# Product-key layer: scatter matmuls and expert-table matmuls issued in turn on TensorE

## The chip, the cores and the metric

The kernel runs on one core of a Trainium2 chip. The metric is the device time of one execution in microseconds. Several executions are timed and the median is taken; one more execution is recorded by the hardware profiler, and all rows below come from that one. Engines: PE is TensorE (PEld its weight loads), DVE VectorE, ACT ScalarE, POOL GpSimd, SP the engine that issues most DMAs.

## The reference

Four layers are applied in turn to x of shape (4, 1024, 256), each to a layer-normed input and added to it: a cross attention with 77 context rows, a product-key expert layer, a second cross attention with rotary embedding, and a routed expert layer. The change is in the second, cut here to what matters:

```python
xn = rmsnorm(x, norm_w)
q = (xn @ w_q.T).reshape(b, t, H, 2, DK)               # H = 8 heads
sim1 = einsum('bthd,hkd->bthk', q[..., 0, :], keys[:, :, 0, :])   # 64 keys
sim2 = einsum('bthd,hkd->bthk', q[..., 1, :], keys[:, :, 1, :])
s1, i1 = top_k(sim1, 8); s2, i2 = top_k(sim2, 8)
fs, pk = top_k(all pairs s1 + s2, 8)                    # 8 of 64 per head
fi = the expert numbers i1 * 64 + i2 of those pairs     # of 4096 experts
hidden = gelu(einsum('btd,bthkd->bthk', xn, expert_down[fi])) * relu(fs)
out = einsum('bthk,bthkd->btd', hidden, expert_up[fi])
```

## The kernel before

Instead of gathering rows for every token, the product-key layer (`product_key_experts`) multiplies all tokens by the whole table of 4096 experts and masks the result. The 4096 tokens are 16 pairs of 128-token tiles; a step handles one pair m, in two buffers (p = m % 2). Each engine runs its own program of steps, written out by hand, and they meet in semaphores only. Steps 0, 1, 14 and 15 stand alone; steps 2 to 13 are a hardware loop of two steps per turn, so a jump follows steps 3, 5, 7, 9 and 11.

PE's `step(m)` has eight chunks (`NG`), and then the outputs. A chunk k has:

- two groups of scatter matmuls (`weights`, line 824) for pair m. A group is 8 token places (`TB`) by 2 parts: 16 matmuls with a 128x128 fp16 one-hot matrix as weights (`rows`) and 64 moving columns (`cols`). It builds in PSUM (`ps_w`, two buffers, written with a step of 8 fp32 words) the score that each expert has for each token. It waits for `one_hot` (DVE has expanded the chunk) and for `weighted` of two groups earlier (the PSUM buffer is free).
- two groups of expert-table matmuls (`hidden`, line 809) for the next pair m + 1: 12 matmuls of 256 columns each, three fp16 products that stand for one fp32 product, into `ps_h` (two buffers). It waits for `hid_ready` of two groups earlier.
- three similarity matmuls of 512 columns (`similarities`, line 793) for pair m + 1.

After the chunks come four transposes (`turn`, line 780) for pair m + 2, and `outputs(m)`: 128 fp32 matmuls of `hid` by the up table (line 834), which wait until all 16 groups are `weighted`. After 106 of them stand the four transposes of `selections(m + 1)` (line 846), which wait for `sel` from DVE; 22 output matmuls follow.

DVE's `step(m)`: `norm` (line 977), `expand(m, 0)`, and then for each k `expand(m, k + 1)` (lines 1063, 1065, 1070: the one-hot operands of a chunk, double-buffered) followed by `weigh(m, k)` (line 1081: `hid` times `ps_w`, one instruction per group, released by `w_ready`). After `weigh(m, 6)` stands `finish(m - 1)` (lines 1091 to 1102: residual sum and its statistics), in the place of the expansion that the last chunk no longer needs. After `weigh(m, 7)` comes `winners(m + 1)` (lines 995 to 1045): the top-8 searches over both tiles of the next pair, whose last instruction writes `sel`; then `split` (line 1122).

ACT's `step(m)`: GELU of each of the 16 `hidden` groups (line 917), the copies of the similarities, and, after `selections`, the copy of the transposed table `selT` (line 924), which `expand` of the next step waits for. SP loads and stores one pair per step (256 KB each).

Of the kernel before, what the change touches and what calls it, by code (L numbers as in the profile page):

```python
# [22 lines left out]
DC = D // P  # L23
# [577 lines left out]
PARTS = 2  # L601
# [5 lines left out]
TB = 8  # L607
# [23 lines left out]
def product_key_experts(nc, x_in, x_out, mv, pk, up_d, ident_d, identh_d, iota8_d, iota_d):  # L631
# [12 lines left out]
    with ExitStack() as ctx:  # L644
        def sb(name, shape, dt=F32):
            return ctx.enter_context(nc.sbuf_tensor("pe_" + name, shape, dt))

        def sem(name):
            return ctx.enter_context(nc.semaphore("pe_" + name))

        def ps(name, shape, dt=F32):
            return ctx.enter_context(nc.psum_tensor("pe_" + name, shape, dt))
# [4 lines left out]
        NG = P // TG  # L657
        BPG = NB // NG
        HG = NF // 2

        down_hi, down_lo = sb("down_hi", [P, DC, NF, P], F16), sb("down_lo", [P, DC, NF, P], F16)
# [4 lines left out]
        x_hi, x_lo = sb("x_hi", [P, 2, DC, T2], F16), sb("x_lo", [P, 2, DC, T2], F16)  # L666
# [29 lines left out]
        rows = sb("rows", [P, 2, TG, P], F16)  # L696
        eq = sb("eq", [P, TG, 2 * NF], F16)
        cols = sb("cols", [P, 2, PARTS, TG, 2 * NF], F16)
        xr, xo = sb("xr", [P, 2, D]), sb("xo", [P, 2, D])
        st, ag = sb("st", [P, 2, 6]), sb("ag", [P, 2, 2])  # L700
        ps_h, ps_w, ps_o = ps("ps_h", [P, 2, 2, T2]), ps("ps_w", [P, 2, 2 * NF, TB]), ps("ps_o", [P, 2, D])
# [12 lines left out]
        h_ready, hid_ready, one_hot, eq_ready, w_ready, weighted = (sem(n) for n in (  # L714
            "h_ready", "hid_ready", "one_hot", "eq_ready", "w_ready", "weighted"))
# [43 lines left out]
        @block.tensor  # L759
        def _(pe):  # L760
            pe.wait_ge(pk.keys_loaded, 48)
            for c in range(DC):
                if c:
                    pe.wait_ge(fold_copied, c)
                for s in range(NS):
                    last = pe.matmul(ps_s[:, s // PH, (s % PH) * NKEYS:(s % PH + 1) * NKEYS],
                                     wq[:, s, c * P:(c + 1) * P], kT[:, s, :], start=True, stop=True)
                last.then_inc(fold_ready, 1)
            pe.wait_ge(consts, 16 * 4)

            def turn(m):

                pe.wait_ge(y_ready, m + 1)
                if not (isinstance(m, int) and m < 2):
                    pe.wait_ge(selT_copied, m - 1)
                elif m == 1:
                    pe.wait_ge(xT_ready, 1)
                for q in range(2):
                    for c in range(DC):
                        last = pe.transpose(ps_t[:, c, q * P:(q + 1) * P], y[:, q, c * P:(c + 1) * P], ident[:])  # L780
                last.then_inc(yT_ready, 1)

            def similarities(m, p, q, quarter):

                i = m * 2 + q
                if quarter == 0:
                    if isinstance(i, int) and i == 0:
                        pe.wait_ge(fold_split, 1)
                    else:
                        pe.wait_ge(sim_ready, i)  # L790
                g, k = divmod(quarter, DC)
                for n, (x_part, w_part) in enumerate(((x_hi, fold_hi), (x_lo, fold_hi), (x_hi, fold_lo))):
                    last = pe.matmul(ps_s[:, g, :], x_part[:, p, k, q * P:(q + 1) * P], w_part[:, k, g * BANK:(g + 1) * BANK],
                                     start=(k == 0 and n == 0), stop=(k == DC - 1 and n == 2))
                if quarter == 3:
                    last.then_inc(s_ready, 1)

            def hidden(m, p, g):

                if g == 0:  # L800
                    pe.wait_ge(x_split, m + 1)
                n = m * HG + g
                if not (isinstance(n, int) and n < 2):
                    pe.wait_ge(hid_ready, n - 1)
                for j in range(2):
                    f = 2 * g + j
                    for c in range(DC):
                        for n, (w_part, x_part) in enumerate(((down_hi, x_hi), (down_hi, x_lo), (down_lo, x_hi))):
                            last = pe.matmul(ps_h[:, g % 2, j, :], w_part[:, c, f, :], x_part[:, p, c, :],  # L809
                                             start=(c == 0 and n == 0), stop=(c == DC - 1 and n == 2))  # L810
                last.then_inc(h_ready, 1)

            def weights(m, g):

                n = m * NB + g
                if g % BPG == 0:
                    pe.wait_ge(one_hot, m * NG + g // BPG + 1)
                if not (isinstance(n, int) and n < 2):
                    pe.wait_ge(weighted, n - 1)
                buf = (g // BPG) % 2  # L820
                for t in range(TB):
                    at = (g % BPG) * TB + t
                    for k in range(PARTS):
                        last = pe.matmul(ps_w[:, g % 2, :, t], rows[:, buf, at, :], cols[:, buf, k, at, :],  # L824
                                         start=(k == 0), stop=(k == PARTS - 1))
                last.then_inc(w_ready, 1)

            def outputs(m, p, between=None):
                pe.wait_ge(weighted, (m + 1) * NB)
                if not (isinstance(m, int) and m == 0):  # L830
                    pe.wait_ge(summed, m * 2)
                for q in range(2):
                    for f in range(NF):
                        last = pe.matmul(ps_o[:, q, :], hid[:, p, f, q * P:(q + 1) * P], up[:, f, :],  # L834
                                         start=(f == 0), stop=(f == NF - 1))
                        if between and q == 1 and f == NF - 12:
                            between()
                last.then_inc(out_ready, 1)

            def selections(m):  # L840

                pe.wait_ge(sel_ready, m + 1)

                pe.wait_ge(xT_ready, m + 2 if not (isinstance(m, int) and m == PAIRS - 1) else PAIRS)
                for k in range(SEL):
                    last = pe.transpose(ps_sel[:, k, :], sel[:, k].rearrange("p q k -> p (q k)"), identh[:])  # L846
                last.then_inc(selT_ready, 1)

            def step(m, p, turns=True):

                for k in range(NG):
                    for b in range(BPG):
                        weights(m, k * BPG + b)
                    for g in range(k * HG // NG, (k + 1) * HG // NG):
                        hidden(m + 1, 1 - p, g)
                    similarities(m + 1, 1 - p, k * 2 // NG, k % 4)
                if turns:
                    turn(m + 2)
                outputs(m, p, between=lambda: selections(m + 1))

            turn(0)

            pe.wait_ge(limit, 4)
            for k in range(2):
                last = pe.transpose(ps_o[0:1, 0, k * P:(k + 1) * P], peaks[:, k:k + 1], ident[:])
            last.then_inc(most_ready, 1)
            pe.wait_ge(limit, 5)
            pe.matmul(ps_o[:, 1, 0:2], one_row[:], most[:], start=True, stop=True).then_inc(most_ready, 1)
            pe.wait_ge(x_split, 1)
            for q in range(2):  # L870
                for quarter in range(4):
                    similarities(0, 0, q, quarter)
            turn(1)
            pe.wait_ge(down_split, 1)
            for g in range(HG):
                hidden(0, 0, g)
            selections(0)
            pe.wait_ge(up_loaded, 16)
            step(0, 0)
            step(1, 1)  # L880
            with pe.Fori(1, PAIRS // 2 - 1) as mm:
                for p in range(2):
                    step(mm * 2 + p, p)
            step(PAIRS - 2, 0, turns=False)
            for g in range(NB):
                weights(PAIRS - 1, g)
            outputs(PAIRS - 1, 1)
# [694 lines left out]
```

## Time and profile before

| | |
|---|---|
| median of 3 runs | 2003.34 us (2002.65 to 2003.77) |
| profiled execution | 2007.74 us, span 2005.9 us |
| granted TensorE clock, mean | 0.940 |
| PE busy | 1803.1 us, 90% of the span, 13836 matmuls |
| weight loads (PEld) busy | 1553.0 us, 77% |
| DVE busy | 1518.4 us, 76% |
| ACT busy | 528.7 us, 26% |
| product-key steps 0 to 14 | from 374 us to 1420 us of the span |

Times within the span are counted from its start. Busy is the time in which at least one instruction of the engine is on record; the end of a matmul's record is modelled, and matmuls overlap, so the distance between the starts of two matmuls says how long one holds PE. A row of a timeline has start, length, engine, line, operation, operands and count; in brackets stands how long the engine was idle before it and what released it. "issue" is time in which the engine waited for nothing that the profile shows.

### The profile page before, as it was taken

What the parts mean: (1) busy time and instruction counts of PE and PEld (TensorE: products, weight loads), DVE (VectorE), ACT (ScalarE), POOL (GpSimd) and SP (SyncE); (2) the same over time, 40 slices, a digit from 0 to 9 for tenths busy, and PEclk for the clock granted to TensorE, in tenths of its full rate; (3) what the DMA queues carried; (4) which work ended last, traced back from release to release, by engine and by line L of the source; (5) the groups of instructions that cost most, each with busy time, mean ns of one, the idle gap of its engine ahead of it and who ended that gap; (6) DMA issues with size and microseconds to landing.
All of it is one profiled execution on the core that took longest, in us unless ns stands there. A gap on an engine that the chain in (4) does not pass through costs nothing. (4 is left out here: it accounts for less than half of the span.)

```text
span 2005.9 us, 39931 instructions
## 1 busy us (share of the span) xinstructions
PE 1803.1 (90%) x13836; PEld 1553.0 (77%) x13836; DVE 1518.4 (76%) x5071; ACT 528.7 (26%) x916; POOL 137.6 (7%) x182
## 2 busy tenths in 40 slices
PE   3999986899999999999999999999776499998676
PEld 2888874788888888888888888888655388887644
DVE  5677767988898898888888888988834378885433
ACT  1444434312212211221222122112002144443121
POOL 2000000000000000000000000000021011110534
PEclk7999996999999999999999999999988699998588
DMA  8111112000000000000000000000027711110131
GB/s 274 45 52 47 52 38 108 7 2 17 17 1 18 17 1 18 17 17 2 17 17 2 17 17 18 1 12 12 11 60 71 165 52 52 49 52 22 67 106 53
DMA packets 64525, 81.37 MB, mean 41 GB/s; under 512 B 15835, under 2 KB 57765, under 8 KB 63606
## 3 DMA queue, kind: packets, MB, share of 16 engines
q1 hardware_dynamic: 52502, 58.27, 11.1%
q0 software_dynamic: 7712, 16.88, 2.8%
q10 hardware_dynamic: 4160, 4.19, 0.7%
q8 instruction: 96, 1.57, 0.3%
q14 instruction: 55, 0.45, 0.1%
HBM read 59.05 MB, written 25.30 MB: 42 GB/s over the span
## 5 line engine op out<-in xcount | busy, mean ns | idle before, releaser
L834 PE MATMUL pe_ps_o<-pe_up,pb_hid 128*128 128x256 f32 x2048 | 449.7, 381 | 1.9 <-DVE pb_hid L1081 1.9
L834 PEld LDWEIGHTS pe_ps_o<-pe_up,pb_hid 128*128 128x128 f32 x2048 | 388.0, 191 | 54.0 <-DVE pb_hid L1081 2.1
L917 ACT ACTIVATE pb_hid<-pe_ps_h,pe_back 128x512 f32<-128x512 f32 x256 | 175.8, 687 | 500.8 <-PE pe_ps_h L809 500.8
L824 PEld LDWEIGHTS pe_ps_w<-pe_cols,pe_rows 128*128 128x128 f16 x4096 | 242.1, 124 | 54.7 <-issue 15.0
L809 PE MATMUL pe_ps_h<-pe_x_hi,pe_down_hi 128*128 128x256 f16 x1024 | 282.6, 276 | 1.1 <-ACT pb_hid L917 1.1
L809 PE MATMUL pe_ps_h<-pe_x_lo,pe_down_hi 128*128 128x256 f16 x1024 | 279.2, 273 | 0.0
L809 PE MATMUL pe_ps_h<-pe_x_hi,pe_down_lo 128*128 128x256 f16 x1024 | 279.1, 273 | 0.0
L824 PE MATMUL pe_ps_w<-pe_cols,pe_rows 128*128 128x64 f16 x4096 | 253.6, 248 | 25.1 <-DVE pe_cols L1070 12.9
L1081 DVE TENSOR_TENSOR pb_hid<-pb_hid,pe_ps_w 128x512 f32<-128x512 f32 x256 | 172.2, 684 | 73.1 <-PE pe_ps_w L824 72.7
L354 PEld LDWEIGHTS a_ps_v<-a_vals_bd,a_pT 128*128 128x128 f32 x1280 | 187.4, 192 | 31.3 <-issue 3.3
L354 PE MATMUL a_ps_v<-a_vals_bd,a_pT 128*128 (+1 forms) x1280 | 192.4, 282 | 0.2
L330 PE MATMUL a_ps_s<-a_keys_bd,a_qT 128*128 (+1 forms) x512 | 179.6, 433 | 3.1 <-DVE a_pr L541 2.7
L539 DVE TENSOR_REDUCE a_mx<-a_ps_s 128x4 f32<-128x308 f32 x256 | 121.4, 474 | 77.6 <-PE a_ps_s L330 75.9
L1070 DVE TENSOR_TENSOR pe_cols<-pe_eq,pe_selT 128x1024 f16<-128x1024 f16 x256 | 164.4, 682 | 0.0
L430 ACT ACTIVATE a_pr<-a_pr 128x616 f32<-128x616 f32 x128 | 91.8, 717 | 257.2 <-DVE a_pr L541 257.2
L1065 DVE TENSOR_TENSOR pe_rows<-pe_selT,pe_iota 128x2048 f16<-128x2048 f16 x128 | 155.8, 1217 | 0.0
L541 DVE TENSOR_TENSOR a_pr<-a_ps_s,a_mx 128x308 f32<-128x308 f32 x256 | 122.4, 478 | 8.8
L809 PEld LDWEIGHTS pe_ps_h<-pe_x_hi,pe_down_hi 128*128 128x128 f16 x1024 | 103.5, 101 | 11.6 <-ACT pb_hid L917 1.4
L809 PEld LDWEIGHTS pe_ps_h<-pe_x_lo,pe_down_hi 128*128 128x128 f16 x1024 | 103.5, 101 | 10.2
L809 PEld LDWEIGHTS pe_ps_h<-pe_x_hi,pe_down_lo 128*128 128x128 f16 x1024 | 100.2, 98 | 11.7
L425 ACT ACTIVATE a_pT<-a_ps_t 128x384 f32<-128x384 f32 (+1 forms) x256 | 102.4, 426 | 21.4 <-PE a_ps_t L340 21.3
L924 ACT ACTIVATE pe_selT<-pe_ps_t 128x1024 f16<-128x1024 f16 x16 | 16.4, 1023 | 329.3 <-PE pe_ps_t L846 329.3
(210 smaller groups left out, 2378.2 us busy)
## 6 DMA issues: line engine op xcount, KB each, us to landing
slots_d<-in_blank SPq DMA_DIRECT2D x1, 4160.0 KB, 69.8
re_taken<-slots_d SPq DMA_DIRECT2D x8, 520.0 KB, 7.1
a_x_all<-in_x ACTq DMA_DIRECT2D x4, 1024.0 KB, 14.5
a_xr<-in_x SPq DMA_DIRECT2D x32, 128.0 KB, 2.1
a_xa<-in_x POOLq DMA_DIRECT2D x32, 128.0 KB, 2.3
pb_hid<-in_down SPq DMA_DIRECT2D x1, 4096.0 KB, 18.6
x<-a_xo SPq DMA_DIRECT2D x32, 128.0 KB, 1.7
pe_x<-x SPq DMA_DIRECT2D x16, 256.0 KB, 3.0
```

The costliest lines, as they stand in the source:

```text
L330: pe.matmul(bank, qT[:, p, k // 2, :], keys_bd[:, k // 2, j // TPB, (k % 2) * GRP:(k % 2 + 1) * GRP, :], start=(mask is None), stop=True). ...
L354: last = pe.matmul(ps_v[:, u * VW:(u + 1) * VW], pT[:, k % 2, c - GROUPS[k % 2], :], vals_bd[:, i // TPB, u * UC + c, :], start=(c == 0), ...
L425: act.activation(pT[:, k % 2, 0:n], ps_t[:, k % 2, 0:n], ACT.Copy).then_inc(pT_copied, 1)
L539: dve.tensor_reduce(mx[:, p, k], s, AX.X, ALU.max).then_inc(max_ready, 1)
L541: dve.tensor_tensor(to, s, mx[:, p, k].unsqueeze(2).broadcast_to([P, GRP, SK]), ALU.subtract).then_inc(sub_ready, 1)
L809: last = pe.matmul(ps_h[:, g % 2, j, :], w_part[:, c, f, :], x_part[:, p, c, :], start=(c == 0 and n == 0), stop=(c == DC - 1 and n == 2))
L824: last = pe.matmul(ps_w[:, g % 2, :, t], rows[:, buf, at, :], cols[:, buf, k, at, :], start=(k == 0), stop=(k == PARTS - 1))
L834: last = pe.matmul(ps_o[:, q, :], hid[:, p, f, q * P:(q + 1) * P], up[:, f, :], start=(f == 0), stop=(f == NF - 1))
L917: act.activation(hid[:, p, 2 * g:2 * g + 2, :], ps_h[:, g % 2], ACT.Gelu, scale=back[:, 0:1]).then_inc(hid_ready, 1)
L1065: dve.tensor_tensor(rows[:, buf].rearrange("p t (a b) -> p t a b", b=2), selT[:, 0, at].unsqueeze(2).broadcast_to(wide), iota[:].unsqueeze ...
L1070: last = dve.tensor_tensor(cols[:, buf, part].rearrange("p t (a b) -> p t a b", b=2), halves, selT[:, 2 + part, at].unsqueeze(2).broadcast ...
L1081: dve.tensor_tensor(v, v, ps_w[:, g % 2].rearrange("p (q f) t -> p q f t", q=2), ALU.mult).then_inc(weighted, 1)
```

## The change

PE's program for a step is reordered within each chunk; nothing else is touched. Where a chunk had two groups of scatter matmuls followed by two groups of expert-table matmuls, it now has two mixed groups (`weights_and_hidden`). A mixed group takes one scatter matmul, one expert-table matmul, and so on for 12 of each, and then the last four scatter matmuls. The waits of both kinds stand at the head of the mixed group; `h_ready` is given by the twelfth expert-table matmul, `w_ready` by the sixteenth scatter matmul at the end of the group. The plain `hidden` and `weights` stay for the groups of pair 0 ahead of step 0 and for step 15. The instructions and their operands are the same.

```diff
-            def hidden(m, p, g):
+            def hidden_free(m, g):
 
                 if g == 0:
                     pe.wait_ge(x_split, m + 1)
                 n = m * HG + g
                 if not (isinstance(n, int) and n < 2):
                     pe.wait_ge(hid_ready, n - 1)
-                for j in range(2):
-                    f = 2 * g + j
-                    for c in range(DC):
-                        for n, (w_part, x_part) in enumerate(((down_hi, x_hi), (down_hi, x_lo), (down_lo, x_hi))):
-                            last = pe.matmul(ps_h[:, g % 2, j, :], w_part[:, c, f, :], x_part[:, p, c, :],
-                                             start=(c == 0 and n == 0), stop=(c == DC - 1 and n == 2))
+
+            def hidden_product(p, g, at):
+
+                j, c, n = at // (3 * DC), at // 3 % DC, at % 3
+                w_part, x_part = ((down_hi, x_hi), (down_hi, x_lo), (down_lo, x_hi))[n]
+                return pe.matmul(ps_h[:, g % 2, j, :], w_part[:, c, 2 * g + j, :], x_part[:, p, c, :],
+                                 start=(c == 0 and n == 0), stop=(c == DC - 1 and n == 2))
+
+            def hidden(m, p, g):
+
+                hidden_free(m, g)
+                for at in range(6 * DC):
+                    last = hidden_product(p, g, at)
                 last.then_inc(h_ready, 1)
 
-            def weights(m, g):
+            def weight(g, t, k):
+
+                buf, at = (g // BPG) % 2, (g % BPG) * TB + t
+                return pe.matmul(ps_w[:, g % 2, :, t], rows[:, buf, at, :], cols[:, buf, k, at, :],
+                                 start=(k == 0), stop=(k == PARTS - 1))
+
+            def weights_free(m, g):
 
                 n = m * NB + g
                 if g % BPG == 0:
                     pe.wait_ge(one_hot, m * NG + g // BPG + 1)
                 if not (isinstance(n, int) and n < 2):
                     pe.wait_ge(weighted, n - 1)
-                buf = (g // BPG) % 2
+
+            def weights(m, g):
+
+                weights_free(m, g)
                 for t in range(TB):
-                    at = (g % BPG) * TB + t
                     for k in range(PARTS):
-                        last = pe.matmul(ps_w[:, g % 2, :, t], rows[:, buf, at, :], cols[:, buf, k, at, :],
-                                         start=(k == 0), stop=(k == PARTS - 1))
+                        last = weight(g, t, k)
+                last.then_inc(w_ready, 1)
+
+            def weights_and_hidden(m, p, g):
+
+                weights_free(m, g)
+                hidden_free(m + 1, g)
+                for t in range(TB):
+                    last = weight(g, t, 0)
+                    if t < TB - 2:
+                        hidden_product(1 - p, g, 2 * t)
+                    last = weight(g, t, 1)
+                    if t < TB - 2:
+                        last_hidden = hidden_product(1 - p, g, 2 * t + 1)
+                        if t == TB - 3:
+                            last_hidden.then_inc(h_ready, 1)
                 last.then_inc(w_ready, 1)
...
             def step(m, p, turns=True):
 
                 for k in range(NG):
-                    for b in range(BPG):
-                        weights(m, k * BPG + b)
-                    for g in range(k * HG // NG, (k + 1) * HG // NG):
-                        hidden(m + 1, 1 - p, g)
+                    for g in range(k * BPG, (k + 1) * BPG):
+                        weights_and_hidden(m, p, g)
                     similarities(m + 1, 1 - p, k * 2 // NG, k % 4)
                 if turns:
                     turn(m + 2)
```

## Rows read from the trace of the kernel before

**Rows 1.** Timeline of PE, one chunk from 938.10, and a later chunk's start.
```profile
938.10 1.95 PE L824 MATMUL pe_ps_w<-pe_cols,pe_rows 128*128 128x64 f16 x32
...
942.50 0.38 PE L793 MATMUL pe_ps_s<-pe_fold_hi,pe_x_hi 128*128 128x512 f16 x1
...
943.15 1.95 PE L824 MATMUL pe_ps_w<-pe_cols,pe_rows 128*128 128x64 f16 x32
...
963.37 1.95 PE L824 MATMUL pe_ps_w<-pe_cols,pe_rows 128*128 128x64 f16 x32
```

**Rows 2.** Timeline of DVE, the last two chunks of that step.
```profile
960.90 0.68 DVE L1063 TENSOR_TENSOR pe_eq<-pe_selT,pe_iota 128x1024 f16<-128x1024 f16 x1
...
964.46 0.69 DVE L1081 TENSOR_TENSOR pb_hid<-pb_hid,pe_ps_w 128x512 f32<-128x512 f32 x1 [0.54 <-PE pe_ps_w L824]
...
965.96 0.87 DVE L1091 SCALAR_TENSOR_TENSOR pe_xo<-pe_ps_o,pe_w_unit,pe_xr 128x256 f32<-128x256 f32 x2
...
969.51 0.69 DVE L1081 TENSOR_TENSOR pb_hid<-pb_hid,pe_ps_w 128x512 f32<-128x512 f32 x1 [1.18 <-PE pe_ps_w L824]
970.41 0.69 DVE L1081 TENSOR_TENSOR pb_hid<-pb_hid,pe_ps_w 128x512 f32<-128x512 f32 x1 [0.21 <-PE pe_ps_w L824]
971.01 2.11 DVE L995 MAX8 pe_top<-pe_sim 128x8 f32<-128x64 f32 x16
```

**Rows 3.** Waits, 373 to 1420 us: us in total, times, longest.
```profile
PE pe_ps_w L824 <- DVE pe_cols L1070: 12.9, 6, 4.3
...
PEld pe_ps_t L846 <- DVE pe_sel L1045: 6.7, 15, 0.6
```

**Rows 4.** Timelines of PE and DVE around the selections, two steps.
```profile
925.59 0.30 DVE L1045 TENSOR_SCALAR pe_sel<-pe_col 128x64 f16<-128x64 f32 x2
...
925.95 0.40 PE L846 MATMUL pe_ps_t<-pe_identh,pe_sel 128*128 128x128 f16 x4
...
968.42 1.95 PE L824 MATMUL pe_ps_w<-pe_cols,pe_rows 128*128 128x64 f16 x32
...
973.91 23.04 PE L834 MATMUL pe_ps_o<-pe_up,pb_hid 128*128 128x256 f32 x106
...
996.83 0.30 DVE L1045 TENSOR_SCALAR pe_sel<-pe_col 128x64 f16<-128x64 f32 x2
...
997.18 0.40 PE L846 MATMUL pe_ps_t<-pe_identh,pe_sel 128*128 128x128 f16 x4 [0.22 <-DVE pe_sel L1045]
```

**Rows 5.** Close-ups 938.09 to 938.11, 938.12 to 938.13, and 939.79 to 940.00.
```profile
938.10 0.22 PE L824 MATMUL pe_ps_w<-pe_cols,pe_rows 128*128 128x64 f16 x1
...
938.10 0.28 PE L824 MATMUL pe_ps_w<-pe_cols,pe_rows 128*128 128x64 f16 x2
...
939.86 0.30 PE L809 MATMUL pe_ps_h<-pe_x_hi,pe_down_hi 128*128 128x256 f16 x1
939.86 0.12 PEld L809 LDWEIGHTS pe_ps_h<-pe_x_lo,pe_down_hi 128*128 128x128 f16 x1
939.99 0.27 PE L809 MATMUL pe_ps_h<-pe_x_lo,pe_down_hi 128*128 128x256 f16 x1
```

**Rows 6.** Windows: length, PE busy (count), granted clock, DMA; timeline of PE after waits.
```profile
930.00:934.00 4.00, 2.11 (x24) 1.00 0.01 4
...
370.70:377.50 6.80, 3.73 (x34) 0.50 0.14 40
...
1432.20:1439.00 6.80, 5.20 (x49) 4.70 (x46) 6.80 (x11) 0.00 (x0) 0.00 (x0) 0.50 0.00 0
1452.70:1456.10 3.40, 3.40 (x10) 2.69 (x9) 0.00 (x0) 0.00 (x0) 0.00 (x0) 0.50 0.00 0
...
373.77 2.50 PE L824 MATMUL pe_ps_w<-pe_cols,pe_rows 128*128 128x64 f16 x22 [4.27 <-DVE pe_cols L1070]
...
933.03 1.96 PE L824 MATMUL pe_ps_w<-pe_cols,pe_rows 128*128 128x64 f16 x32 [1.89 <-DVE pe_cols L1070]
...
1431.17 2.66 PE L824 MATMUL pe_ps_w<-pe_cols,pe_rows 128*128 128x64 f16 x32 [2.19 <-DVE pb_hid L1081]
```

## The prediction

> **What bounds the kernel now.** I began with the page. It has PE busy for nine tenths of the span and DVE for three quarters (the table above), so either could set the end; shares of a whole span do not say which wait decides in the stage that the diff touches. That stage is the product-key layer, whose steps fill 374 to 1420 us. Call a scatter matmul (line 824, 64 columns) W, an expert-table matmul (line 809, 256 columns) H, a similarity matmul (line 793, 512 columns) S.
>
> Next the timeline of PE over one chunk [rows 1]: 32 W from 938.10 to 939.86, where the first H starts [rows 5] (1.76 us, 55 ns each), 24 H up to 942.50 (2.64 us, some 109 ns each), 3 S up to 943.15. A chunk takes 5.05 us with no gap; the one from 963.37 to 968.42 is as long [rows 1, 4]. So inside the eight chunks PE is the bound. DVE needs 3.0 us for one expansion (960.90 to 963.92, where the idle time ahead of the weighing at 964.46 begins) and 0.60 for each of two weighings, some 4.2 us, and idles 0.54 and 0.21 us before them, waiting for W [rows 2].
>
> Then the list of waits over the stage [rows 3]. PE has only two kinds of wait on DVE, and both come outside the chunks: the selections of line 846 on `sel` (6.7 us in 15 times, counted at its weight loads) and the first W of a step on `cols`. That names the second bound. I followed it on the two timelines [rows 2, 4]. The last weighing of a step starts at 970.41, 1.99 us after the last chunk began at 968.42. `winners` follows at once (971.01) and ends with `sel` at 997.13. PE has by then run S, the turn and 106 output matmuls, begun at 973.91 at 216 ns each, and would be at the selections at 996.83; it goes on at 997.18. In the step before, `sel` ended at 925.89 and the selections ran at 925.95 [rows 4]. So PE and DVE reach the selections together, DVE up to 0.35 us later. There is no slack at this place: what starts `winners` later stops PE by as much. From the selections the table copy, `expand` and the next step's W follow, so a delay there goes into the next step in full.
>
> **What the change does to PE.** It adds and removes no instruction in the 15 steps with both kinds; it reorders 32 W and 24 H of each chunk. The question is whether a W beside an H costs less than its 55 ns. The close-up of the two switches answers it [rows 5]. Each H load starts with the matmul ahead of it (939.86 with 939.86, 939.99 with 939.99), so one load is ahead, no more. After S, whose 216 ns cover the load of the first W, the second W is already there by 938.13, at most 0.03 us behind the first at 938.10, yet its record ends 0.06 later: a W streams for about 28 ns, and the second, begun at once, stands another 28 ns until its weights are in. The rest of the 55 ns is the next load. At the other switch the first H is recorded with 0.30 instead of 0.27 and holds PE for 0.13 (939.86 to 939.99) instead of 0.11: it waits 28 ns for its weights, which could begin loading only when the last W had its own. So the cost of a switch is the longer of the streaming matmul and the next load: W then H 56, H then W 109, W then W 56, H then H 109. In turn: 28 + 137 = 165 ns a pair; in blocks: 56 + 109 = 165. The W loads were never the part that could hide, since the H load after each W takes their place behind the same 28 ns. I cost the reordering at nothing, with bounds from both sides: 28 ns saved on each of 24 W per chunk (0.67 us) and 28 ns lost on each (the 0.13 us of that first H on top of a full 55). The value is near neither end, because both observed switches fit the one rule.
>
> The Trainium skill, in "TensorE: Matmul & The Clock Gate", section "Step-by-step: what each phase is for", says that PE's queue can pull weight loads ahead of matmuls in flight when they go to the background weight buffer. If that reached two loads ahead, each W in a pair would cost 28 ns and the sum would be that of rival A. The trace shows one load ahead.
>
> **What it does to DVE's chain.** In blocks the last W of a step's last chunk comes 1.70 us after the chunk begins. In turn all 24 H but none of S stand ahead of it: 2.64 us more (less some 0.01 where the switches fall). The last weighing therefore starts 4.62 us into the chunk instead of 1.99: 2.63 us late. Nothing else holds it: the weighing before it is released 2.2 us into the chunk, and `finish` (965.96 to 968.33, 2.4 us [rows 2]) would end by 2.6. `winners` then runs as before (the last weighing starts 26.7 us ahead of the end of `sel` in the step shown, 0.35 less where PE did not have to wait); the second half of its input comes from the last S, which ends at the same time as now and is needed 5.4 us after `winners` begins. PE's outputs start at their old place: they need the last weighing, done at 5.25, and begin at 5.49. So PE still arrives at the selections 28.4 us into the count and finds `sel` at 31.0 to 31.3: a stall of 2.6 to 3.0 us where there was 0 to 0.35.
>
> Elsewhere the new waits are covered. The table copy behind the selections and DVE's `expand` start 2.63 later too, as does the tail of 22 output matmuls; their order relative to each other stays. Inside the chunks DVE weighs its second group after the chunk's last W, expands for 3.0 us, and is ready 3.2 us into the next chunk, of which the following one needs the result at 5.05; the first weighing then ends at 3.8 and the second is released at 4.6. Without that 0.85 us of cover PE would wait at each chunk; it does not. The wait for `hid_ready`, now ahead of a mixed group, needs a GELU of two groups (4.4 us) earlier. No DMA moves; SP's stores and loads shift with their step.
>
> Term one: 15 steps (m = 0 to 14) x 2.63 = **39.5 us**.
>
> **The clock.** A stall may lower PE's granted clock. The trace has both outcomes near this length [rows 6]: a wait at the loop's jump (1.89 us idle before 933.03; five steps have one) left the clock at 1.00; a wait of 2.19 us, the second of its kind in a row, was followed by 6.8 us at 0.50; one of 4.27 us had 0.50 too. A stall of 2.6 to 3.0 lies between; I take 9 of 15. Price: 1452.7 to 1456.1, behind another wait, passed at 0.50 with PE busy throughout, so 3.4 us did the work of 1.7. Five of the 15 steps end at the loop's jump, where PE waits about 2 us for `cols` anyway, which hides it: a third of the nine. Term two: 6 x 1.7 = **10.2 us** (ends: 0, and 15 x 1.7 = 25.5).
>
> **Sum.** 39.5 + 10.2 = 49.7. The profiled execution is 2007.7 us with a span of 2005.9 and would become 2057.4; the shown runs have a median of 2003.3, 4.4 lower, all of it outside what changes. Predicted: 2003.3 + 49.7 = **2053 us**.
>
> **Rivals.**
> - A, faster: the loads get two ahead, so each W beside an H costs 28 ns. A chunk loses 0.67 us (4.38, still above DVE's 4.2); a step saves 8 x 0.67 = 5.4 and pays 2.63. 15 x 2.75 = 41 less: 1962, or 1972 with the clock term. It beats the delay from 2.63 / 192 = 14 ns saved per W in a pair. For it: the loads are a separate queue. Against: the close-up [rows 5], where no load starts earlier than the matmul ahead of it. 8 in 100.
> - B, much slower: the 55 ns of a W is not its load but its write (every eighth word of the bank), so a pair costs 55 + 137. That adds 0.67 per chunk, 5.4 per step: 15 x 8.0 + 10 = 130, 2133. Against it: 28 ns between the first two W after S. 6 in 100.
> - C, nothing changes: the late `sel` hides behind PE's tail. It would need 2.6 us of slack at the selections; the rows have none. 4 in 100.
> - Without a fall of the clock the forecast gives 2043, with a fall at each stall 2068; both are inside it. A remainder of 2 in 100 I cannot name.
>
> **How the numbers follow.** The forecast has 80 in 100. Its range is 2039 (2.4 us of stall, no fall) to 2068, and it leaves out A, B, C and the remainder, 20 in 100. About 0.2%, 4 us, is what a measurement can tell from no change. Faster: A and a part of the remainder, 0.09; same: C, 0.04; slower: 0.87.
>
> **What would show it.** Right: chunks of 5.05 us; W then H 28 ns apart and H then W 137; the last weighing 4.6 us after the last chunk's start; PE idle 2.6 to 3.0 us before each of 15 selections and DVE no longer waited on elsewhere. Wrong: a chunk of 4.4 (A) or 5.7 (B), or selections without a stall (C). The clock's share shows in the granted clock of the tails behind the selections.

## The result and the profile after

| | before | after |
|---|---|---|
| median of 4 runs each | 2003.55 us | 2054.06 us (2053.53 to 2055.19) |
| profiled execution, span | 2005.9 us | 2053.3 us |
| granted TensorE clock, mean | 0.940 | 0.936 |
| first scatter matmul of step 0 to that of step 15 | 1045.8 us | 1097.6 us |

The changed kernel is slower: the ratio is 1.025, with a 95% interval of 1.0233 to 1.0268. The forecast was 2053 us. The stage that the diff touches grew by 51.8 us in the profiled execution; the rest of the span got 4.4 us shorter without having changed.

The first rows are PE's timeline of the changed kernel, the beginning and the end of a step's last chunk (start, length, engine, line; lines 823 and 810 are the scatter and the expert-table matmul now). They answer to [rows 1] and [rows 5].

```profile
989.67 0.22 PE L823 MATMUL pe_ps_w<-pe_cols,pe_rows 128*128 128x64 f16 x1
...
994.73 0.22 PE L823 MATMUL pe_ps_w<-pe_cols,pe_rows 128*128 128x64 f16 x1
994.75 0.30 PE L810 MATMUL pe_ps_h<-pe_x_hi,pe_down_hi 128*128 128x256 f16 x1
994.89 0.22 PE L823 MATMUL pe_ps_w<-pe_cols,pe_rows 128*128 128x64 f16 x1
994.92 0.30 PE L810 MATMUL pe_ps_h<-pe_x_lo,pe_down_hi 128*128 128x256 f16 x1
...
998.91 0.39 PE L823 MATMUL pe_ps_w<-pe_cols,pe_rows 128*128 128x64 f16 x4
999.11 0.41 PE L793 MATMUL pe_ps_s<-pe_fold_hi,pe_x_hi 128*128 128x512 f16 x1
```

From one scatter matmul to the next 0.16 us pass, some 0.03 of them before the expert-table matmul starts and 0.14 behind it. The chunk from 989.67 to 994.73 has 5.06 us, as before. PE gained nothing and lost nothing inside a chunk.

DVE's timeline over the same chunk, for [rows 2]:

```profile
994.28 0.69 DVE L1108 TENSOR_TENSOR pb_hid<-pb_hid,pe_ps_w 128x512 f32<-128x512 f32 x1 [0.83 <-PE pe_ps_w L823]
994.89 0.87 DVE L1118 SCALAR_TENSOR_TENSOR pe_xo<-pe_ps_o,pe_w_unit,pe_xr 128x256 f32<-128x256 f32 x2
...
997.58 0.69 DVE L1108 TENSOR_TENSOR pb_hid<-pb_hid,pe_ps_w 128x512 f32<-128x512 f32 x1 [0.31 <-issue]
999.34 0.69 DVE L1108 TENSOR_TENSOR pb_hid<-pb_hid,pe_ps_w 128x512 f32<-128x512 f32 x1 [1.07 <-PE pe_ps_w L823]
999.94 2.12 DVE L1022 MAX8 pe_top<-pe_sim 128x8 f32<-128x64 f32 x16
```

The last weighing starts at 999.34, 4.61 us into the chunk that began at 994.73, where it was 1.99; `winners` follows at 999.94. At the selections, for [rows 4], DVE's timeline:

```profile
1025.76 0.29 DVE L1072 TENSOR_SCALAR pe_sel<-pe_col 128x64 f16<-128x64 f32 x2
```

and PE's:

```profile
1026.11 0.40 PE L875 MATMUL pe_ps_t<-pe_identh,pe_sel 128*128 128x128 f16 x4 [2.82 <-DVE pe_sel L1072]
1026.35 6.65 PE L863 MATMUL pe_ps_o<-pe_up,pb_hid 128*128 128x256 f32 x22
...
1032.84 0.22 PE L823 MATMUL pe_ps_w<-pe_cols,pe_rows 128*128 128x64 f16 x1
```

PE stands 2.82 us before the four transposes, and the 22 output matmuls behind them take 6.65 us instead of 4.97, which leads to the clock. The list of waits over the stage, for [rows 3] (us in total, times, longest):

```profile
PEld pe_ps_t L875 <- DVE pe_sel L1072: 45.4, 15, 3.2
...
PE pe_ps_w L823 <- DVE pe_cols L1097: 8.3, 5, 2.1
```

The wait for `sel` grew from 6.7 to 45.4 us in the same 15 times: 38.7 us, which is 2.6 a step. The wait for `cols` at the loop jumps stayed about the same (8.3 us in all; of the 12.9 in [rows 3], 4.3 stood ahead of step 0, which leaves 8.6). Windows, for [rows 6] (length; busy time and count of PE, PEld, DVE, ACT and POOL; granted clock; DMA share and GB/s):

```profile
664.90:668.40 3.50, 3.50 (x27) 2.92 (x26) 2.23 (x4) 0.69 (x1) 0.00 (x0) 0.51 0.00 0
733.20:736.60 3.40, 3.40 (x9) 2.69 (x8) 2.81 (x5) 0.41 (x1) 0.00 (x0) 0.50 0.02 5
1026.70:1030.10 3.40, 3.40 (x10) 2.65 (x9) 2.81 (x5) 0.95 (x1) 0.00 (x0) 0.51 0.02 5
952.60:956.00 3.40, 3.40 (x18) 3.00 (x17) 0.89 (x4) 1.02 (x1) 0.00 (x0) 1.00 0.04 10
```

and on PE's timeline the first scatter matmul behind one loop jump:

```profile
663.65 0.23 PE L823 MATMUL pe_ps_w<-pe_cols,pe_rows 128*128 128x64 f16 x1 [2.02 <-DVE pe_cols L1097]
```

Behind the selections of steps 4 (733) and 8 (1027) the clock was at its lower level (0.50) for 3.4 us and the window holds 9 or 10 matmuls; behind those of step 7 (953) it was not, and the window holds 18. Over the stage I count eight such falls: seven behind selections (steps 0, 4, 5, 6, 8, 10, 12) and one behind a wait at a loop jump (663.65).

### The profile page after: what moved, and what is told of

Same layout as the page of the kernel before. It is cut to its first block and busy times, and to the rows that moved or that the text cites. A ratio compares the mean times of both kernels' runs of the same rounds, so it can differ in the third digit from the quotient of the medians.

```text
span 2053.3 us, 39966 instructions
## 1 busy us (share of the span) xinstructions
PE 1815.4 (88%) x13836; PEld 1559.6 (76%) x13836; DVE 1515.1 (74%) x5071; ACT 529.3 (26%) x916; POOL 137.6 (7%) x182
## 5 line engine op out<-in xcount | busy, mean ns | idle before, releaser
L823 PE MATMUL pe_ps_w<-pe_cols,pe_rows 128*128 128x64 f16 x4096 | 570.6, 229 | 23.3 <-DVE pe_cols L1097 12.5
L823 PEld LDWEIGHTS pe_ps_w<-pe_cols,pe_rows 128*128 128x128 f16 x4096 | 446.1, 124 | 42.9 <-issue 15.0
L863 PE MATMUL pe_ps_o<-pe_up,pb_hid 128*128 128x256 f32 x2048 | 459.4, 386 | 2.1 <-DVE pb_hid L1108 1.9
L863 PEld LDWEIGHTS pe_ps_o<-pe_up,pb_hid 128*128 128x128 f32 x2048 | 395.1, 194 | 56.8 <-DVE pb_hid L1108 2.7
L810 PE MATMUL pe_ps_h<-pe_x_hi,pe_down_hi 128*128 128x256 f16 x1024 | 306.6, 299 | 0.9 <-ACT pb_hid L944 0.9
L810 PE MATMUL pe_ps_h<-pe_x_lo,pe_down_hi 128*128 128x256 f16 x1024 | 306.6, 299 | 0.0
L810 PE MATMUL pe_ps_h<-pe_x_hi,pe_down_lo 128*128 128x256 f16 x1024 | 306.5, 299 | 0.0
```

Of the source, the lines that this page charges most:

```text
L810: return pe.matmul(ps_h[:, g % 2, j, :], w_part[:, c, 2 * g + j, :], x_part[:, p, c, :], start=(c == 0 and n == 0), stop=(c == DC - 1 and ...
L823: return pe.matmul(ps_w[:, g % 2, :, t], rows[:, buf, at, :], cols[:, buf, k, at, :], start=(k == 0), stop=(k == PARTS - 1))
```

## The experiments

The theory after the result: turn-taking is free on PE; the whole loss is due to the place of the last scatter matmul of a step, which starts `winners` late, and to the clock. The first rival: turn-taking itself costs, by its pairs or by the waits at the head of the mixed groups. The second is the step of the prediction that no result had yet tested: that the 55 ns of a scatter matmul are the load of the next weights, against the write into every eighth word of PSUM. Both give 165 ns for a pair, so the changed kernel's trace can't tell them apart.

**In turn but for the last chunk.** From the changed kernel:

```diff
                 for k in range(NG):
-                    for g in range(k * BPG, (k + 1) * BPG):
-                        weights_and_hidden(m, p, g)
+                    if k < NG - 1:
+                        for g in range(k * BPG, (k + 1) * BPG):
+                            weights_and_hidden(m, p, g)
+                    else:
+                        for g in range(k * BPG, (k + 1) * BPG):
+                            weights(m, g)
+                        for g in range(k * BPG, (k + 1) * BPG):
+                            hidden(m + 1, 1 - p, g)
```

> In turn in chunks 0 to 6, in blocks in the last chunk of each step. Theory (turn-taking is free on PE; only the late last weighing of a step costs): the last weighing starts 1.99 us into its chunk again, no stall at the selections beyond 0.35 us, chunks of 5.05 us, the time of the kernel before, 2003 to 2005 us. Rival (a pair in turn costs more than in blocks, or the other waits of the mixed groups cost): seven eighths of the 50 us stay, about 2047.

Measured: 2027.11 us, ratio 1.0093 (1.0079 to 1.0107) to the kernel before, which had 2007.48 beside it. Neither: 19.6 us. DVE's timeline around the start of the last chunk, which is at 978.73, shows why.

```profile
978.29 0.69 DVE L1114 TENSOR_TENSOR pb_hid<-pb_hid,pe_ps_w 128x512 f32<-128x512 f32 x1 [0.83 <-PE pe_ps_w L823]
978.89 0.87 DVE L1124 SCALAR_TENSOR_TENSOR pe_xo<-pe_ps_o,pe_w_unit,pe_xr 128x256 f32<-128x256 f32 x2
...
981.58 1.28 DVE L1114 TENSOR_TENSOR pb_hid<-pb_hid,pe_ps_w 128x512 f32<-128x512 f32 x2 [0.31 <-issue]
982.79 2.12 DVE L1028 MAX8 pe_top<-pe_sim 128x8 f32<-128x64 f32 x16
```

The second weighing of the chunk before is released at its end, in turn, and `finish` (2.4 us) stands behind it on DVE. The last two weighings run back to back from 981.58, 2.85 us into the chunk, the second of them at 3.45 in this step, instead of 1.99. I had followed `finish` for the chunk in turn, where it fits in, and forgot it for a chunk in blocks. So the chunk ahead of the last counts too, through DVE. The list of waits has

```profile
PEld pe_ps_t L875 <- DVE pe_sel L1078: 24.2, 15, 2.1
```

That is 17.5 us more than in the kernel before. The clock fell behind two loop jumps besides (waits of 1.98 and 1.93 us).

**In turn in the first five chunks** (the same edit with `k < NG - 3`), to test that reading.

> In turn in chunks 0 to 4, in blocks in chunks 5 to 7. Theory (in the run with only the last chunk in blocks DVE was late because the weighing of chunk 6 ended with its chunk and the residual sum of 2.4 us stood behind it): three chunks in blocks let DVE catch up, the last weighing starts 1.99 us into its chunk, no stall beyond 0.4 us, the time of the kernel before within 0.2%, though 120 of 192 pairs of each step are in turn. Rival (turn-taking itself costs): five eighths of the 19 us of the run with seven chunks in turn, 12 us, stay.

Measured: 2007.89 us, ratio 1.0010 (1.0001 to 1.0019) to 2005.74. The last weighing starts at 1.99 in all 15 steps and the wait for `sel` is back to its old size:

```profile
PEld pe_ps_t L875 <- DVE pe_sel L1078: 6.9, 15, 0.6
```

With five eighths of the pairs in turn PE's chunks are 5.05 us and nothing is lost inside the bound of 0.2%. In this profile the clock fell in two steps, both behind waits at the loop jump, and each fall made its step some 1.65 us longer.

**In turn in the last chunk alone** (`k == NG - 1`).

> In blocks in chunks 0 to 6, in turn in the last chunk of each step. Theory: the whole loss stays with one eighth of the change: 15 x 2.62 = 39 us plus 1.7 us for each fall of the clock that no later wait hides, 2043 to 2060. Rival (the price is spread over the chunks): one eighth of 50 us, about 2010.

Measured: 2054.07 us, ratio 1.0238 (1.0222 to 1.0253) to 2007.48. One eighth of the edit costs nearly all of it (46.6 us, against 50.5 for the whole edit, each within its own set of runs). The last weighing starts at 4.61 in every step.

**No turn-taking, the blocks of the last chunk exchanged.** From the kernel before:

```diff
                 for k in range(NG):
+                    if k == NG - 1:
+                        for g in range(k * HG // NG, (k + 1) * HG // NG):
+                            hidden(m + 1, 1 - p, g)
                     for b in range(BPG):
                         weights(m, k * BPG + b)
-                    for g in range(k * HG // NG, (k + 1) * HG // NG):
-                        hidden(m + 1, 1 - p, g)
+                    if k < NG - 1:
+                        for g in range(k * HG // NG, (k + 1) * HG // NG):
+                            hidden(m + 1, 1 - p, g)
```

> No turn-taking anywhere: the kernel before, with the two blocks of the last chunk of each step exchanged, expert-table matmuls first. Theory (it is the place of the last scatter matmul alone): the last weighing starts 4.6 us into its chunk, PE stalls 2.6 to 3.0 us at the selections, 2043 to 2060 us. Rival (turn-taking itself costs, in the last chunk through its waits): near the kernel before, 2003.

Measured: 2055.70 us, ratio 1.0237 (1.0222 to 1.0253) to 2007.48, and a list of waits like that of the changed kernel:

```profile
PEld pe_ps_t L846 <- DVE pe_sel L1049: 45.5, 15, 3.2
```

The last weighing starts 4.61 us into its chunk here too. So the loss needs no turn-taking at all. In this profile the clock fell behind 14 of the 15 selections, against 7 in the changed kernel, with stalls of the same length.

**Half the dose.** From the kernel before, in the last chunk alone one scatter group, one expert-table group, and again.

```diff
                     for b in range(BPG):
                         weights(m, k * BPG + b)
-                    for g in range(k * HG // NG, (k + 1) * HG // NG):
-                        hidden(m + 1, 1 - p, g)
+                        if k == NG - 1:
+                            hidden(m + 1, 1 - p, k * BPG + b)
+                    if k < NG - 1:
+                        for g in range(k * HG // NG, (k + 1) * HG // NG):
+                            hidden(m + 1, 1 - p, g)
```

> No turn-taking: in the last chunk of each step one scatter group, one expert-table group, one scatter group, one expert-table group; elsewhere as before. Theory: one block of 12 expert-table matmuls, 1.31 us, now stands ahead of the last scatter group, so the last weighing starts 3.30 us into its chunk, PE stalls 1.35 to 1.7 us, too short for a fall of the granted clock: 15 x 1.31 = 20 us, 2023. If stalls of this length lowered the clock too: up to 2040. If there were slack at the selections after all: 2003 to 2010.

Measured: 2024.72 us, ratio 1.0088 (1.0073 to 1.0104) to 2007.48. The last weighing starts at 3.30 in every step, and the wait for `sel` is

```profile
PEld pe_ps_t L846 <- DVE pe_sel L1048: 26.5, 15, 2.0
```

19.8 us more than before, 1.32 a step, and steps 0 to 14 grew by 20.0 us in the profile, beside 17.2 us between the medians. No stall of this length was followed by the lower clock. That separates the two terms: the delay counts in full, and the clock comes on top with the longer stalls alone.

**The other way.** If a late last weighing costs, an early one may gain. From the kernel before:

```diff
                     for b in range(BPG):
                         weights(m, k * BPG + b)
-                    for g in range(k * HG // NG, (k + 1) * HG // NG):
-                        hidden(m + 1, 1 - p, g)
+                    if k < NG - 2:
+                        for g in range(k * BPG, (k + 1) * BPG):
+                            hidden(m + 1, 1 - p, g)
                     similarities(m + 1, 1 - p, k * 2 // NG, k % 4)
+                for g in range(HG - 2 * BPG, HG):
+                    hidden(m + 1, 1 - p, g)
...
                     if g == HG // 2 - 1:
                         similarities(m + 1, 0)
-                similarities(m + 1, 1)
+                    if g == HG - 3:
+                        similarities(m + 1, 1)
...
-                    if k == 6 and before:
+                    if k == 3 and before:
                         finish(m - 1, 1 - p)
```

> The other way: blocks, but the scatter groups of the last chunk come ahead of the expert-table groups of the last two chunks (both similarity groups stay behind their scatter groups), the residual of the pair before is summed after the fourth weighing in place of the seventh, and ScalarE copies the second half of the similarities after the fourteenth GELU in place of the sixteenth. Theory: the last weighing starts some 2.6 us earlier, the selections no longer wait (0 to 0.4 us a step) and the wait of about 2 us at each of the five loop jumps goes too: 1990 to 1994 us. Rival (the jump's wait is the loading of code and stays whatever comes before): 2000. Rival (DVE gets behind inside the chunks, since the sum stands there): over 2003.

Measured: 1990.57 us, ratio 0.9941 (0.9928 to 0.9955) to 2001.93. DVE's timeline at the end of step 9, ahead of a loop jump:

```profile
1054.47 0.29 DVE L1049 TENSOR_SCALAR pe_sel<-pe_col 128x64 f16<-128x64 f32 x2
1054.68 0.68 DVE L1126 SCALAR_TENSOR_TENSOR pe_x_lo<-pe_xT,pe_x_hi 128x512 f16<-128x512 f32 x1
1058.12 0.73 DVE L981 TENSOR_SCALAR pe_y<-pe_x,mv,pe_scale 128x256 f32<-128x256 f32 x2 [2.76 <-issue]
```

PE's over the same stretch:

```profile
1057.38 0.39 PE L846 MATMUL pe_ps_t<-pe_identh,pe_sel 128*128 128x128 f16 x4
1057.61 4.97 PE L834 MATMUL pe_ps_o<-pe_up,pb_hid 128*128 128x256 f32 x22
1062.41 0.83 PE L824 MATMUL pe_ps_w<-pe_cols,pe_rows 128*128 128x64 f16 x12
```

`sel` is ready 2.6 us ahead of PE, PE goes through the selections and into the next step without idle time, and DVE's 2.76 us at the jump pass beside PE's work.

**Adjacent words in PSUM**, for the second rival. From the kernel before:

```diff
-ps("ps_w", [P, 2, 2 * NF, TB])
+ps("ps_w", [P, 2, TB, 2 * NF])
...
-pe.matmul(ps_w[:, g % 2, :, t], rows[:, buf, at, :], cols[:, buf, k, at, :],
+pe.matmul(ps_w[:, g % 2, t, :], rows[:, buf, at, :], cols[:, buf, k, at, :],
...
-ps_w[:, g % 2].rearrange("p (q f) t -> p q f t", q=2)
+ps_w[:, g % 2].rearrange("p t (q f) -> p q f t", q=2)
```

> The kernel before, with the scatter matmuls writing 64 adjacent words of PSUM in place of every eighth; the weighing reads them with the step. Theory (55 ns is the load of the next weights): the 32 scatter matmuls of a chunk still take 1.76 us, time within 0.2% of before unless the weighing gets slower by its read. Rival (55 ns is the strided write): 28 ns each, 0.9 us less in a chunk, DVE then the bound at about 4.2 us a chunk, some 1900 us.

Measured: 1922.45 us, ratio 0.9599 (0.9584 to 0.9613) to 2001.93. PE's timeline of a chunk:

```profile
900.16 1.10 PE L824 MATMUL pe_ps_w<-pe_cols,pe_rows 128*128 128x64 f16 x32
901.10 0.27 PE L809 MATMUL pe_ps_h<-pe_x_hi,pe_down_hi 128*128 128x256 f16 x1
901.21 0.27 PE L809 MATMUL pe_ps_h<-pe_x_lo,pe_down_hi 128*128 128x256 f16 x1
```

All weight loads of line 824 together (count, then ns least/median/most, first and last start):

```profile
L824 PEld LDWEIGHTS pe_ps_w<-pe_cols,pe_rows x4096: 95/98/133, 372.2 to 1367.3; 128*128 128x128 f16 x196
```

The 32 scatter matmuls take 0.94 us, 29 ns each, with the same loads; the first expert-table matmul has 0.27 us and holds PE for 0.11. My theory falls and the rival stands: the 55 ns were the write into every eighth word, and the loads kept up with one matmul per 29 ns, though each is on record with 95 ns or more. A matmul that follows such a write waits for it, which is the 0.30 in [rows 5] that I had read as a wait for weights. The Trainium skill says it in "PSUM — Partial Sum Buffer", section "Specifications (TRN2)": a non-contiguous access pattern slows matmuls significantly. These runs agree, with 55 ns against 29 for 64 columns. DVE's weighing reads with the step now and kept its length, a median of 677 ns against 686. Chunks 0.85 us shorter would give 15 x 8 x 0.85 = 102 us; steps 0 to 14 got 80.5 us shorter. DVE doesn't keep up in every step: the last weighing starts 1.27 to 2.84 us into its chunk, the wait for `sel` grew to 21.5 us, and the clock fell four times. That stays the fastest version of this study, 4% under the kernel before.

**In turn, with adjacent words.** The changed kernel with the same three edits.

> The changed kernel, in turn everywhere, with the scatter matmuls writing 64 adjacent words of PSUM. Theory (no load sticks out, in turn or in blocks, and the place of the last scatter matmul costs): pairs of 28 + 109 ns, chunks of 4.2 us as with dense writes in blocks, the last weighing 3.8 us into its chunk, 15 to 40 us over the dense blocks (1922), 1937 to 1962. Rival (once the writes are dense, turn-taking hides loads): under 1922.

Measured: 1955.36 us, ratio 0.9744 (0.9729 to 0.9759) to 2005.74. PE's timeline, the beginning of two chunks:

```profile
913.67 0.19 PE L823 MATMUL pe_ps_w<-pe_cols,pe_rows 128*128 128x64 f16 x1
913.70 0.27 PE L810 MATMUL pe_ps_h<-pe_x_hi,pe_down_hi 128*128 128x256 f16 x1
913.81 0.19 PE L823 MATMUL pe_ps_w<-pe_cols,pe_rows 128*128 128x64 f16 x1
...
917.87 0.19 PE L823 MATMUL pe_ps_w<-pe_cols,pe_rows 128*128 128x64 f16 x1
```

A pair now takes 0.14 us, 0.11 of it behind the start of the expert-table matmul, and a chunk 4.20, as with adjacent words in blocks (900.16 to 904.37 there). The last weighing starts 3.75 us into its chunk. Turn-taking still costs about 29 us against the blocks (0.9744 against 0.9599), by the same way: the wait for `sel` is 45.6 us against 21.5, and the clock fell eight times in steps 0 to 14 against four.

**Both gains together.** The version with the early last weighing, with adjacent words.

> Both versions that beat the kernel before put together: adjacent PSUM words for the scatter matmuls, and the last chunk's scatter groups early with the residual sum after the fourth weighing. Theory: PE needs some 62 us a step and DVE some 63.5, so DVE is the bound; a part of the selections' stalls (21 us with dense writes alone) goes: 1905 to 1920 us. Rival (DVE too late everywhere, no gain over dense writes alone): 1922 or more.

Measured: 1963.03 us, ratio 0.9786 (0.9772 to 0.9801) to 2005.74: some 37 us slower than adjacent words alone (0.9599), where I had expected a gain. The waits:

```profile
PE pe_ps_w L824 <- DVE pb_hid L1085: 65.3, 34, 4.5
PEld pe_ps_w L824 <- DVE pe_cols L1074: 53.0, 22, 4.6
DVE pe_eq L1067 <- ACT pe_selT L927: 38.5, 15, 4.5
```

Four expert-table groups, 5.2 us, stand between the last scatter matmul and the outputs. DVE waits 38.5 us for the table, since PE comes to the selections late; then PE waits for DVE inside the chunks. In 14 of the 15 steps PE's waits are 1.0 to 1.4 us at the sixth and 2.2 to 2.3 us at the eighth chunk, both behind `finish`, which now stands after the fourth weighing. How much of the loss is due to that place and how much to the late table is not shown. The clock also fell eight times.

**The same with the selections earlier** (`f == NF - 24` in place of `NF - 12`).

> The combined version, with the selections after 94 output matmuls in place of 106. Theory (in the combined version DVE is the bound, its sel is ready 27.6 to 28.8 us into the count, but PE comes to the selections at 30.1 to 31.9 only, so DVE waits 38 us for the table copy): the selections come 2.6 us earlier, most of the 38 us goes, 1925 to 1940 us, near dense writes alone (1922). Rival (DVE's waits for the table are not what makes the combination slow): 1955 to 1963.

Measured: 1981.21 us, ratio 0.9861 (0.9835 to 0.9888) to 2006.84, a miss on the wrong side. The edit left 82 output matmuls ahead of the selections and not the 94 of the expectation, since each of the 12 steps of `f` is two matmuls on record: the selections moved forward twice as far as meant.

```profile
DVE pb_hid L1085 <- PE pe_ps_w L824: 52.0, 25, 5.0
PEld pe_ps_t L846 <- DVE pe_sel L1049: 40.6, 15, 3.3
...
DVE pe_eq L1067 <- ACT pe_selT L927: 6.9, 10, 1.5
```

DVE's wait for the table went, as expected, from 38.5 to 6.9 us. PE's wait for `sel` took its place (40.6 us), 46 output matmuls now follow the selections instead of 22, so DVE in turn waits 52 us for the next step's scatter matmuls, and the clock fell 14 times in the stage. The place that the expectation names, behind 94 matmuls, was not tried.

## Why the prediction was right, and where it was not

The time, 2054 us against 2053, came out of two terms, and both hold. The agreement to 1 us is partly luck: the kernel before has medians from 2001.93 to 2007.48 us in different sets of runs.

- *PE's chunks don't change*: right, 5.05 us. The *reason given for it fell*. The step that failed is "a W streams for about 28 ns ... The rest of the 55 ns is the next load". What the runs showed in its place is the write into every eighth word of PSUM. The sum did not notice, because what sticks out behind a scatter matmul is 28 ns in any order, for a write as for a load: the pair is 165 ns by both. Rival B had the right cause and a wrong price, 55 + 137 for the pair; its write overlaps the start of the next matmul, which is 28 + 137.
- *Bounds of that step*: the gain of 28 ns per scatter matmul was there to be had (adjacent words save 0.85 us a chunk), but not by the order of issue.
- *The last weighing 2.63 us late, paid in full in 15 steps*: right. It was 2.62, and under the half dose a delay of 1.31 cost 1.32 in the wait for `sel`.
- *The stall of 2.6 to 3.0 us at each of the selections*: right, 2.60 to 2.99.
- *`finish` is covered*: right for the changed kernel, where the weighing behind it ends 1.1 us before the last one is released; the first experiment shows that with the last chunk in blocks it is not.
- *The clock, six paid falls at 1.7 us, 10.2*: about right, in part by luck. Seven falls behind selections and one behind a loop jump make eight; seven of them were paid, at 1.6 to 1.7 us, 11.7 in all. That at step 5 hid in the wait for `cols`, as foreseen. The fall behind a loop jump was not foreseen: its wait was 2.02 us, and the five in the kernel before, of 1.61 to 1.89, had passed at the full clock; but one of 2.10 in the changed kernel passed too.

What stays open: which of two stalls of the same length is followed by the lower clock. Seven of 15 were in the changed kernel and 14 of 15 with the blocks exchanged; I have not shown what decides. The spread of the kernel before is why each ratio is taken within its own set of runs.

## What to carry to other kernels

A matmul that holds TensorE longer than its columns say may wait for its weights or for a slow write ahead of it; the start times alone don't tell which, and changing the layout of the output does. Reordering within an engine that is busy throughout moves no busy time, so look at whom the last instruction of the reordered kind releases: here that was the longest chain of the other engine, with no slack behind it. Where two engines meet without slack, shift the releaser in both directions before anything else is tuned, and follow every instruction that stands between on the engine that is released.

## What the runs showed that I had not expected

- 64 fp16 columns written to every eighth fp32 word of PSUM took 55 to 56 ns a matmul, and 29 to adjacent words; weight loads of 128x128 fp16 kept up with one matmul per 29 ns, each on record with 95 to 133 ns.
- VectorE's multiplication of 128x512 fp32 with one operand in PSUM took 686 ns reading adjacent words, and 677 to 686 ns (medians of four runs) reading every 64th.
- Waits of 1.9 to 2.1 us at the loop jumps were followed by the lower clock now and then: once in the changed kernel, twice with five chunks in turn, twice with seven, never in the kernel before (1.61 to 1.89 us). Of the stalls at the selections, those of up to 1.9 us never were (15 with the half dose, 14 with seven chunks in turn), those of 2.1 us in the blocks with adjacent words in 4 of 5, and those of 2.6 to 3.0 us in 7 and in 14 of 15.
